# Upper halves for the maximum round, a clamp at the copy out of PSUM, and denominators by head group, with all five orders written anew

## The edit

The operands of the two maximum rounds become views: the upper 16 bits of each float32 value of `q_slot`, `k_sb` and `qx`, read with a stride of two. The copies go away. The maximum of layer 3 is written in bfloat16 into `combx`, and it is clamped when DVE copies the transposed maxima out of PSUM (`cross_mv`, on ACT before). `moe_sums` writes its rows by head group, so that `moe_spread` becomes four products of 32 rows on four row groups, into two pairs of banks, where it was four of 128 rows into one bank; `moe_attended` is split in two. The quantization of the gate and up weights is done in two parts, with buffers of half the size. `setup_spread` on POOL has eight selects where it had two, and it stands first. The orders of PE, ACT, DVE and POOL are all new.

```diff
+            def upper(ap):
+                return ap.bitcast(BF16).rearrange("p (t two) -> p t two", two=2)[:, :, 1]
...
-                        last = mm(ps[i // 2][:, i % 2, g * P:(g + 1) * P], q_bf[rows_of(i), b % 2, slot, g, :],
-                                  k_bf[rows_of(i), b % 2, g, :], start=False, stop=True, skip_group_check=True)
+                        last = mm(ps[i // 2][:, i % 2, g * P:(g + 1) * P], upper(q_slot[rows_of(i), b % 2, slot, g, :]),
+                                  upper(k_sb[rows_of(i), b % 2, g, :]), start=False, stop=True, skip_group_check=True)
...
-                for g in range(G):
+                for i in range(G):
                     for slot in range(2):
-                        for i in range(G):
-                            last = mm(ps[rows_of(i), 0:P], den_rows[:, 4 * slot + g].rearrange("p a c -> p (a c)"),
+                        for g in range(G):
+                            last = mm(ps[rows_of(g), 0:P], den_rows[:, 4 * slot + i].rearrange("p a c -> p (a c)"),
                                       p_sb[:, 2 * (g // 2) + i // 2, i % 2, g % 2, slot * P:(slot + 1) * P],
...
-            def moe_spread(b, at):
+            def moe_spread(b, at0, at1):
...
                 for g in range(G):
-                    last = mm(ps[:, g * P:(g + 1) * P], spread_rows[:, g].rearrange("p h d -> p (h d)"), w_rec[:],
+                    last = mm(ps[g // 2][:, g % 2, 0:P], spread_rows[rows_of(g)].rearrange("p h d -> p (h d)"), w_rec[rows_of(g), :],
                               start=True, stop=True)
...
-                    last = mm(ps[i // 2][:, i % 2, :], qx_bf[rows_of(i), :], kx_heads[rows_of(i), b % 2], start=True, stop=True)
+                    last = mm(ps[i // 2][:, i % 2, :], upper(qx[rows_of(i), :]), kx_heads[rows_of(i), b % 2], start=True, stop=True)
...
-                copy(k_bf[:, b % 2].rearrange("p g t -> p (g t)"), ps).then_inc(s["kbf_s"], 1)
...
-                act.activation(qx_bf[:], ps[:, 0:P], ACT.Identity, scale=L1_SCALE, bias=bq1_s[:])
...
-                pool.tensor_tensor(q_bf[:, b % 2, slot], q_sb[:, b % 2], selT[:, b, slot, :].unsqueeze(1).to_broadcast([P, G, P]),
-                                   ALU.mult).then_inc(s["qbf_s"], 1)
...
-                dve.tensor_tensor(a_sum[:].rearrange("p g t -> p (g t)"), bank[home["e", b]],
-                                  own[:].rearrange("p g t -> p (g t)"), ALU.mult).then_inc(s["a_s"], 1)
+                dve.tensor_tensor(a_sum[:, 2 * r:2 * r + 2, :], pair[home["e", b][r]][:, :, 0:P], own[:, 2 * r:2 * r + 2, :],
+                                  ALU.mult).then_inc(s["a_s"], 1)
...
-                dve.tensor_scalar(combx[:, :, 0], shift_f[:], -CLAMP, CLAMP, ALU.max, ALU.min).then_inc(s["combx_s"], 1)
...
+                dve.tensor_scalar(mvx[:], bank[home["cx", b]][:, 0:P], -CLAMP, CLAMP, ALU.max, ALU.min).then_inc(s["mvx_s"], 1)
...
+                for n in range(2 * G):
+                    last = pool.affine_select(out=spread_rows[:].rearrange("p (i e) d -> p i e d", i=G),
...
-            setup(); front_rstd(0); front_sq(0); front_rstd(1); front_rn(0); weights_up(0); front_rstd2(0)
+            setup_spread(); setup(); front_rstd(0); front_sq(0); front_rn(0); front_rstd(1); front_rstd2(0)
```

The order of DVE as an instance, at its first call for the fourth layer (`tail_n4(0)`). Before, batch 6's maxima stand ahead of it, after the change batch 4's:

```diff
-            moe_weights(4); moe_max(6, 0, 0); moe_max(6, 0, 1); moe_pick(4, 0); moe_max(6, 1, 0); moe_max(6, 1, 1)
-            cross_max(2, 0); moe_pick(4, 1); cross_max(2, 1); cross_att(1); cross_shift(2); cross_x3(1); tail_n4(0)
+            moe_attended(2, 1); cross_att(0); front_weights(2); cross_x3(0); moe_x2(2); moe_max(4, 0, 0)
+            moe_max(4, 0, 1); tail_n4(0); moe_pick(3, 0); moe_max(4, 1, 0); moe_max(4, 1, 1); moe_weights(3)
```

More of the change, by code:

```diff
@@ L117, in mixed_layers_kernel @@
         n_v, n_e = sb("n_v", [P, D]), sb("n_e", [P, D])
-        h_absmax, h_scale, h_rec = (sb(n, [P, 6 * D // FB]) for n in ("h_absmax", "h_scale", "h_rec"))
-        h_v, h_e = sb("h_v", [P, 6 * D]), sb("h_e", [P, 6 * D])
+        h_absmax, h_scale, h_rec = (sb(n, [P, 3 * D // FB]) for n in ("h_absmax", "h_scale", "h_rec"))
+        h_v, h_e = sb("h_v", [P, 3 * D]), sb("h_e", [P, 3 * D])
         g_tanh, gated = sb("g_tanh", [P, I]), sb("gated", [P, I])
@@ L385, in moe_sums @@
                 ps = take("den", b, at, (s["den_s"], b + 1))
-                for g in range(G):
+                for i in range(G):
                     for slot in range(2):
-                        for i in range(G):
-                            last = mm(ps[rows_of(i), 0:P], den_rows[:, 4 * slot + g].rearrange("p a c -> p (a c)"),
+                        for g in range(G):
+                            last = mm(ps[rows_of(g), 0:P], den_rows[:, 4 * slot + i].rearrange("p a c -> p (a c)"),
                                       p_sb[:, 2 * (g // 2) + i // 2, i % 2, g % 2, slot * P:(slot + 1) * P],
-                                      start=g == 0 and slot == 0, stop=g == G - 1 and slot == 1, skip_group_check=True)
+                                      start=i == 0 and slot == 0, stop=i == G - 1 and slot == 1, skip_group_check=True)
                 last.then_inc(s["den_ps"], 1)
-            def moe_spread(b, at):
+            def moe_spread(b, at0, at1):
                 if b == 0:
@@ L398, in moe_spread @@
                 pe.wait_ge(s["rw_s"], b + 1)
-                ps = take("e", b, at, (s["a_s"], b + 1))
+                ps = (take_pair(at0, (s["a_s"], 2 * b + 1)), take_pair(at1, (s["a_s"], 2 * b + 2)))
+                home["e", b] = at0, at1
                 for g in range(G):
-                    last = mm(ps[:, g * P:(g + 1) * P], spread_rows[:, g].rearrange("p h d -> p (h d)"), w_rec[:],
+                    last = mm(ps[g // 2][:, g % 2, 0:P], spread_rows[rows_of(g)].rearrange("p h d -> p (h d)"), w_rec[rows_of(g), :],
                               start=True, stop=True)
@@ L523, in _ @@
[L523 to L527, removed]
@@ new lines, in _ @@
+            front_logits(1, 6); moe_q(1, 4); moe_v(1, 6); moe_scores(0, 1, 0, 1); front_sel(1, 6); moe_q(2, 7)
+            front_sel(2, 6); moe_values(0, 0, 4); front_wrows(1, 5); moe_max(1, 0, 0, 1); moe_values(0, 1, 4)
+            moe_sums(0, 7); front_n1T(2, 6); moe_max(1, 1, 0, 1); setup_ffn(1, 5); front_fv(2, 6); moe_k(2, 7)
+            front_dots(2, 6); front_sel(3, 4); moe_mv(1, 5); moe_spread(0, 0, 1); front_nrm(2, 4)
+            moe_scores(1, 0, 0, 1); moe_out(0, 6); moe_max(2, 0, 0, 2); front_rt(2, 6); front_wsel(1, 7)
@@ new lines, in _ @@
+            moe_scores(1, 1, 0, 1); moe_values(1, 0, 7); moe_k(3, 6); moe_max(2, 1, 0, 2); moe_v(2, 2)
+            moe_sums(1, 3); moe_mv(2, 6); moe_values(1, 1, 7); cross_n3T(0, 6); moe_scores(2, 0, 0, 2); moe_q(3, 6)
+            moe_v(3, 7); moe_spread(1, 0, 1); moe_values(2, 0, 4); cross_q(0, 6); moe_max(3, 0, 0, 1)
+            moe_scores(2, 1, 2, 3); moe_out(1, 0); cross_max(0, 1, 2); front_n2T(2, 1); moe_sums(2, 6)
+            cross_scores(0, 0, 1); cross_shifts(0, 7); front_logits(2, 4); moe_q(4, 5); moe_values(2, 1, 7)
@@ new lines, in _ @@
+            moe_q(6, 1); moe_spread(3, 1, 3); cross_q(2, 0); front_wrows(2, 1); cross_scores(1, 1, 3); moe_v(5, 4)
+            cross_shifts(1, 5); tail_n4T(0, 0); moe_out(3, 1); cross_shifted(1, 0); moe_max(5, 0, 0, 2)
+            cross_shifted(1, 1); tail_gate(0, 1); moe_scores(4, 0, 0, 3); cross_values(1, 4); front_wsel(2, 5)
+            cross_kv(3, 6); cross_out(1, 7); cross_max(2, 0, 1); moe_scores(4, 1, 2, 3); cross_n3T(3, 0)
+            moe_values(4, 0, 1); moe_q(7, 0); cross_scores(2, 1, 2); cross_shifts(2, 6); moe_sums(4, 7)
@@ new lines, in _ @@
+            front_sel(7, 6); cross_shifted(2, 0); moe_values(4, 1, 0); cross_q(3, 1); cross_shifted(2, 1)
+            moe_k(6, 6); moe_max(5, 1, 1, 2); cross_values(2, 7); cross_kv(4, 6); moe_spread(4, 0, 1); moe_v(6, 4)
+            cross_out(2, 6); moe_mv(5, 7); tail_hiddenT(0, 5); moe_max(6, 0, 0, 3); moe_scores(5, 0, 1, 2)
+            moe_out(4, 0); cross_max(3, 1, 3); tail_n4T(1, 1); tail_gate(1, 0); moe_values(5, 0, 4)
+            moe_scores(5, 1, 1, 3); cross_scores(3, 0, 2); moe_k(7, 2); cross_shifts(3, 6); cross_n3T(4, 7)
@@ new lines, in _ @@
+            tail_down(0, 3); cross_q(4, 7); cross_shifted(3, 0); moe_sums(5, 6); cross_shifted(3, 1)
+            cross_max(4, 0, 1); moe_values(5, 1, 7); cross_values(3, 4); tail_hiddenT(1, 6); cross_kv(5, 7)
+            moe_max(6, 1, 0, 1); cross_shifts(4, 6); tail_down(1, 7); tail_n4T(2, 4); cross_out(3, 5)
+            tail_gate(2, 0); moe_spread(5, 2, 3); cross_scores(4, 1, 2); moe_mv(6, 6); moe_out(5, 7)
+            cross_shifted(4, 0); moe_v(7, 6); cross_shifted(4, 1); moe_scores(6, 0, 0, 1); moe_max(7, 0, 2, 3)
@@ new lines, in _ @@
+            cross_values(4, 0); moe_scores(6, 1, 1, 2); moe_values(6, 0, 6); cross_n3T(5, 7); moe_max(7, 1, 0, 1)
+            cross_out(4, 6); moe_sums(6, 4); cross_q(5, 6); cross_kv(6, 7); moe_mv(7, 6); cross_max(5, 0, 1)
```

(62 more changed lines are left out.)

281 lines of the change are left out of this document (102 added, 179 removed).

## The computation

```python
x = x + cosine(layernorm(x), ctx)        # 64 features
# layer 2: every token picks 2 of 4 experts; attention with 16 heads of 8, per expert, over that expert's tokens
att = einsum("bqhd,bkhd->bhqk", q, k) * 0.5
att = where(valid_k, att, -1e9);  att = softmax(att)
y = einsum("bhqk,bkhd->bqhd", att, v) @ wo[e] + bo[e];  out[token] += w[token, e] * y
# layer 3: cross attention on ctx, 16 heads of 8
attn = softmax(clip(q @ k.T * 8 ** -0.5, -10000, 10000));  x = x + (attn @ v) @ Wo + bo
# layer 4: feed-forward of width 352, with x, the weights and h rounded to FP4 in blocks of 16
x = x + fp4(silu(fp4(x) @ fp4(wg).T) * (fp4(x) @ fp4(wu).T)) @ fp4(wd).T
```

## Baseline

| what | value |
|---|---|
| time, median of 3 runs | 257.39 us (255.84 to 258.81) |
| the profiled execution, its own time | 254.65 us |
| its span, first to last instruction | 252.9 us |
| PE busy | 218.5 us (86%) |
| DVE busy | 190.0 us (75%) |
| ACT busy | 150.8 us (60%) |
| POOL busy | 143.5 us (57%) |
| granted PE clock, mean | 0.969 of full speed |

### Profiler output for the unedited kernel

One profiled execution on the slowest core, in us unless ns is written; L12 is line 12 of the kernel. 1 busy time (PEld: TensorE's weight loads), 2 busy tenths in 40 slices (PEclk: granted clock), 3 DMA queues, 4 the chain that ended last, 5 costly groups with the idle time before them and its releaser, 6 DMA issues.

```text
span 252.9 us, 7792 instructions
## 1 busy us (share of the span) xinstructions
PE 218.5 (86%) x2985; PEld 155.6 (62%) x2985; DVE 190.0 (75%) x384; ACT 150.8 (60%) x406; POOL 143.5 (57%) x220
## 2 busy tenths in 40 slices
PE   0678979999999998999999999999999997975553
PEld 0428847878676777668776766576567665552332
DVE  8762585576659479397589769999998999898870
ACT  3863398974789754872883885664764736333120
POOL 3066499397777078751342485376645947576421
PEclk9999999999999999999999999999999998897795
DMA  5501300000000000000000000000000000000000
GB/s 153 143 24 44 99 0 0 4 3 3 0 6 0 3 3 0 3 4 3 3 4 3 3 3 0 3 4 4 1 3 13 0 3 12 0 13 13 0 21 21
DMA packets 7892, 3.90 MB, mean 15 GB/s; under 512 B 2231, under 2 KB 7857, under 8 KB 7857
## 3 DMA queue, kind: packets, MB, share of 16 engines
q1 hardware_dynamic: 6272, 2.63, 3.9%
q10 hardware_dynamic: 1584, 0.79, 1.1%
HBM read 2.89 MB, written 0.52 MB: 14 GB/s over the span
## 4 chain that ended last, share of the span: by engine, by line
PE 66%; DVE 16%; issue 8%; ACT 5%; POOL 3%; ACTq 1%; POOLq 0%; DVEq 0%
PE pair L363 6%; PE pair L389 6%; PE pair L377 6%; PE pair L300 5%; DVE pair L1377 3%; PE pair L401 3%; PE pair L325 2%; PE pair L477 2%; PE pair L455 2%; PE pair L413 2%; PE pair L480 2%; PE pair L335 2%; PE pair L244 2%; PE pair L298 2%; PE pair L515 2%
## 5 line engine op out<-in xcount | busy, mean ns | idle before, releaser
L1330 DVE TENSOR_REDUCE comb<-pair 128x8 bf16<-128x1024 f32 x32 | 38.2, 1224 | 9.3 <-PE pair L340 9.2
L1006 ACT ACTIVATE p_sb<-pair 128x1024 f32<-128x1024 f32 x32 | 31.6, 1021 | 16.5 <-PE pair L367 16.4
L1377 DVE TENSOR_SCALAR pair<-pair 128x1024 f32<-128x1024 f32 x16 | 19.2, 1226 | 7.1 <-PE pair L455 7.1
L625 POOL TENSOR_SCALAR ln_var<-ln_sq 128x1 f32<-128x1 f32 (+2 forms) x22 | 4.3, 196 | 35.4 <-ACT junk L835 35.4
L722 POOL TENSOR_TENSOR q_slot<-q_sb,selT 128x512 f32<-128x512 f32 x16 | 18.2, 1156 | 9.0 <-PE pair L367 9.0
L713 POOL TENSOR_TENSOR q_bf<-q_sb,selT 128x512 bf16<-128x512 f32 x16 | 18.5, 1161 | 5.1 <-ACT q_sb L964 2.5
L1365 DVE TENSOR_REDUCE shift_f<-pair 128x8 f32<-128x1024 f32 x16 | 19.2, 1217 | 0.4 <-PE pair L441 0.3
L363 PE MATMUL pair<-q_slot,k_sb 32*128 32x256 f32 x256 | 18.4, 399 | 1.1 <-issue 0.7
L377 PE MATMUL pair<-p_sb,v_sb 128*32 128x256 f32 x256 | 17.1, 384 | 0.0
L1067 ACT ACTIVATE px<-pair 128x1024 f32<-128x1024 f32 x16 | 16.1, 1025 | 1.4 <-PE pair L466 1.3
L389 PE MATMUL pair<-p_sb,den_rows 128*32 128x128 f32 x512 | 15.6, 274 | 0.0
(11 more groups left out here) (248 smaller groups left out, 618.9 us busy)
## 6 DMA issues: line engine op xcount, KB each, us to landing
out_dram<-result SPq DMA_DIRECT2D x8, 64.0 KB, 1.6
wq_load<-in_L_ffn_wq_dram ACTq DMA_DIRECT2D x1, 256.0 KB, 3.1
wk_load<-in_L_ffn_wk_dram ACTq DMA_DIRECT2D x1, 256.0 KB, 3.7
wv_sb<-in_L_ffn_wv_dram ACTq DMA_DIRECT2D x1, 256.0 KB, 4.3
wo_sb<-in_L_ffn_wo_dram SPq DMA_DIRECT2D x16, 16.0 KB
x_sb<-in_x_dram SPq DMA_DIRECT2D x1, 256.0 KB, 4.3
x_sb<-in_x_dram SPq DMA_DIRECT2D x1, 192.0 KB, 3.0
c_sb<-in_ctx_dram SPq DMA_DIRECT2D x1, 192.0 KB, 4.3
```

The source lines that it names most:

```text
L1006: act.activation(p_sb[:, 2 * gp + r].rearrange("p k a t -> p (k a t)"), pair_row[home["s", b, gp][r]], ACT.Exp).then_inc(s["exp_s"], 1)
L1330: dve.tensor_reduce(comb[:, b % 2, slot, 2 * r:2 * r + 2, :, 0].rearrange("p i g -> p (i g)"), pair[home["mx", b, slot][r]][:].rearrange(" ...
L1377: dve.tensor_scalar(ps, ps, -CLAMP, CLAMP, ALU.max, ALU.min).then_inc(s["clip_s"], 1)
```

## Expected

PE was taken to bound the middle, with DVE nearly as full from about 150 us. Terms -6.6 - 1 + 1.5 + 0.8 - 1 were summed to -5.3 us, taking 257.4 to about 252 us, between 245 and 258.5.

## Timing with the edit

Slower: a run takes 0.95% more time than it did.

| kernel | time, median | ratio to the kernel before (95% interval) |
|---|---|---|
| before | 256.62 us (12 runs) | 1 |
| after | 258.19 us (12 runs) | 1.0095 (1.0052 to 1.0137) |

The account below looks back on a forecast made before the run.

Parts of the forecast that it names:

- The start: Nine linked POOL operations ahead of the identity, about 3 us, ending past 4.70 where POOL joins the chain: 0.8 us lost.
- The spread: Eight PE instructions a batch go from 1.09 to 0.27 us: 0.82 us saved in each of eight batches, 6.6 us.
- The rival I named: Stride-two reading slows the maximum round's 256 products; PE gains 3.6 us or more, end near 260 us; slower: chance 0.13.
- The copies: Copies that go, 18.5 us on POOL alone, are off the chain; shorter waits and freer order save perhaps 1 us.
- DVE's extra instruction: A second DVE instruction a batch for the attended product, 0 to 0.69 us each: 1.5 us more in all.
- The new order: Last layer taken up two batches sooner, where DVE has room, moving work out of the full part: 1 us saved.

## Afterwards

### Why the prediction was wrong

The forecast was 252 us, faster by 5.3 us; the kernel became 0.95% slower, about 2.4 us. The step that failed is the largest term of the sum: PE time saved by the shorter spread was counted as time saved by the kernel, 6.6 us, and next to nothing of it reached the end. The start was priced too low, which turned no gain into a loss, and PE's clock was no term at all. The sum itself was also added up wrongly: its terms -6.6, -1, +1.5, +0.8 and -1 make -6.3 us and not -5.3, so the forecast should have read 251 us, further from what was measured.

- **The start: the right place, the wrong size, and the main cause that the change came out slower.** The change puts nine linked POOL operations (a memset and eight selects that build the spread's matrix) ahead of the identity matrix, which the first products need. I counted them as 3 us and as 0.8 us of loss. They took 4.8 us, the first variance began at 6.54 us instead of 4.70 (1.8 us), and they are the head of the chain of waits. With the identity first again and the selects in POOL's idle gaps, the ratio to the old kernel was 0.9997 instead of 1.0095. With nine such operations added to the old kernel it was 1.0061 (1.0015 to 1.0107). So 0.6 to 1.0% of the time hangs on the order of two setup calls, most or all of the loss of 0.95%. Part of it comes by PE's clock: with the operations added, the old kernel's PE came to full speed near 33 us instead of 29.
- **The spread: PE saved most of what I said, the kernel next to nothing.** The spread is the group of four products a batch that brings each head's factor to its output rows; the change makes them 32 rows deep instead of 128. I priced the saving at 0.82 us a batch. It was 0.66 (1.09 to 0.43 us for eight instructions), 5.3 us of PE work in all. But I took PE's saved time for saved time of the kernel. With the spread alone put back to 128 rows the kernel took the same time within the noise, 1.0104 (1.0039 to 1.0168) times the old one against 1.0095 (1.0052 to 1.0137); had the 5.3 us reached the end it would have been near 1.03. The traces say where it went. Between batch 1 and batch 7 the six spreads gave 2.3 us of 4.0, and PE waited no longer there than with the long spread (5.7 against 6.8 us); DVE was busy 22 of 25 us in the last part of that time, but that it set the pace isn't shown. And from 64.0 to 70.8 us the changed kernel's PE ran at half speed, which it didn't with the long spread; the reciprocal of batch 1 came 2.1 us later. The Trainium skill, "TensorE: Matmul & The Clock Gate", section on packing small matmuls, gives 3.07 times for four row tiles of 512 columns; here four row groups of 128 columns gave 1.09 / 0.43 = 2.5 times.
- **The step that was missing: PE's clock.** I priced all PE work at full speed. In the traces the products of the new order ran at half speed until about 36.6 us, those of the old until about 29, and the stretch at 64 us came on top. Up to the last output of the cross attention PE was busy 36.2 us at half speed against 22.3, worth 7.0 us of PE time, more than the work that the change took off (3.8 us by the same reckoning). That the clock of the front matters at the end was shown: with 22 unused products in PE's idle times of the first 31 us and nothing else changed, the ratio fell from 1.0095 to 0.9938. The traced pair overstates the difference. The old kernel's traced execution had an unusually high clock (0.969, where 44 of 45 further runs had 0.945 to 0.962), and in the traces of two variants of the old kernel, one with unused products and one with nine operations added at the start, the clock was at half near 64 us too, for 3.4 us each. So a stretch there isn't the change's own; in the changed kernel it was twice as long. The Trainium skill, "TensorE: Matmul & The Clock Gate", section on the HAM clock gate, says that the throttled state is the default and that activity releases it; the slow front agrees with that.
- **The rival I named: no.** It said that reading every second half-word slows the products of the maximum round. It cost next to nothing: in the time after 84 us, all at full speed, one such product took 214 ns before and after, and a group of 16 took 0.22 us in the chain before and 0.23 after. Over the whole kernel the 256 products took 7.3 us instead of 6.9. The 14 ns apiece that I gave for them come from such groups of 16; the row that I named, 6.9 us for 256, gives 27.
- **The copies: gone, and no effect of theirs seen.** POOL lost 16.5 us and ACT 7.5 us of work. I gave this 1 us. No run put the copies back alone, so whether they were worth anything isn't shown.
- **DVE's extra instruction: smaller than priced.** Splitting the product with the spread factors took DVE's time for it from 5.5 to 6.1 us, 0.6 us where I had 1.5; DVE as a whole went from 190.0 to 189.8.
- **The new order: the gain of 1 us isn't seen.** The first two results of the last layer end at 163.9 and 172.1 us instead of 189.5 and 207.8, but the last output of the cross attention comes later (233.2 against 226.5 us) and the last result as well (256.7 against 250.9). After the first denominators nothing of the 5.4 us that they were late (57.8 against 52.4 us) was won back. The new order was not run apart from the rest.

What stays open: how those 5.4 us divide. Moving the nine operations moved the first denominators by 0.7 us where the clock rose about as late as before, and by 1.8 and 2.4 us where the clock's rise moved as well. The rest lies between the slow clock and the new order of PE's front, which weren't separated, since extra products didn't keep the old kernel's clock up in its front. And two attempts to keep the clock up at 64 us, by moving and by filling the one-column products that stand there, failed; what decides whether that stretch comes, and how long it lasts, isn't known.

### What to carry to other kernels

A setup operation whose result is first read at 62 us cost up to 1% when it stood ahead of the first thing that the other engines wait for, and nothing that shows in an idle gap; look at what heads the chain of waits before moving setup. Work taken off the busiest engine need not be time of the kernel: here about 0.6 of it came through where PE was busy 95% of the time and DVE 83%, and a half-speed stretch elsewhere took even that back. So price each stretch by itself, give the clock a term, and read early products by their durations. When an edit puts work in another place, read from the trace whether that place is idle: the selects put later measured 1.0152 times the old kernel in a busy place and 0.9997 in idle gaps.

### What the runs showed of the hardware that was not expected

- The granted clock fell to half while PE was full: in the changed kernel PE was busy 26.56 of the 27.30 us before the stretch that began at 64.0 us, and all through it. And the stretch from 62.9 to 66.3 us ran at full speed in the kernel before and at half in the one that differed by extra products before 20 us alone, with the same order of work; with nine POOL operations more at the start it was at half from 63.6 to 67.0 us, PE being busy all through it. The Trainium skill, "TensorE: Matmul & The Clock Gate", section on HAM oscillation, puts such falls down to gaps in which PE is idle; these runs differ from that, and the measurement decides.
- Extra products in PE's idle times raised the clock early but didn't hold it: in the changed kernel with 22 of them it was at half again from 9.6 to 19.8 and from 26.7 to 33.5 us, with PE busy 9.05 of the first 10.2 us.
- A select on 128x128 float32 took 0.42 us on POOL with a pattern of three levels, against 0.29 us for the identity's plain one, and in a linked chain the next one began about 0.13 us after the last had ended.
